# Graph attention: one matmul moved ahead of the node maxima, one accumulation moved between shift and scan

## The edit

Two moves within the loop body, and one more wait. On VectorE, the second accumulation of step n-2 (sums of the second four tiles) goes from ahead of the shift to behind it, ahead of the scan. On PE, the matmul that writes the negated scores into m_ps goes from just ahead of the eight matmuls that bring the node maxima to the edges to the head of the group that brings the running maxima to the nodes; there it waits for the previous shift, the last reader of m_ps. No instruction is added or removed apart from that wait.

```diff
@@ VectorE @@
                     if st.real():
                         dve.drain()
                         score(st, 1).then_inc(scored, 1)
-                    if st.real(-2):
-                        accumulate(st, 1)
                     if st.real(-1):
                         n = st.n(-1)
                         dve.wait_ge(brought, f.at(brought, n))
                         dve.wait_ge(weighed, f.at(weighed, n, back=1))
                         V.tensor_reduce(shift[:], m_ps.rearrange("p t c h -> p t h c"), AX.X, ALU.add).then_inc(shifted, 1)
+                    if st.real(-2):
+                        accumulate(st, 1)
                     if st.real():
                         n, r = st.n(), st.slot()
                         dve.wait_ge(s_turned, f.at(s_turned, n))
@@ TensorE @@
                         pe.wait_ge(topped, f.at(topped, n))
                         pe.wait_ge(hot_copied, f.at(hot_copied, n))
                         pe.wait_ge(fell, f.at(fell, n, back=1))
+                        pe.wait_ge(shifted, f.at(shifted, n, back=1))
+                        T_.matmul(m_ps[:, :, 3, :], minus_ident[:], sg[st.n_slot(2, -1)][:], start=True, stop=True)
                         if not first:
 
                             T_.matmul(top_ps, far[:], T.absent[:, ds(n * S, S)].unsqueeze(2).to_broadcast([P, S, HEADS]), start=True, stop=False)
@@
                         pe.wait_ge(merged, f.at(merged, n))
                         pe.wait_ge(shifted, f.at(shifted, n, back=1))
                         parts = high(mn[r][:].rearrange("p c a h -> p (c a h)")).rearrange("p c (a h) -> p c a h", a=2)
-                        T_.matmul(m_ps[:, :, 3, :], minus_ident[:], sg[st.n_slot(2, -1)][:], start=True, stop=True)
                         for t in range(S):
                             op = T_.matmul(m_ps[:, t, 0:3, :], to_edge[r][:, t * P:(t + 1) * P], parts[:, :, t // B, :], start=True, stop=True)
                         op.then_inc(brought, 1)
```

## The program it belongs to

```python
for l in range(L):
    ...
    q_dst = Q[dst]
    kt = _typed_transform(K[src], W_E[l], edge_type)
    scores = jnp.sum(q_dst * kt, axis=-1) / scale
    scores = scores * mu[l].T[edge_type]
    m = jax.ops.segment_max(scores, dst, num_segments=N)
    m = jnp.maximum(m, -1000000000.0)
    e = jnp.exp(scores - m[dst])
    s = jax.ops.segment_sum(e, dst, num_segments=N)
    w = e / (s[dst] + 1e-10)
    agg = jax.ops.segment_sum(V[src] * w[..., None], dst, num_segments=N)
    ...
```

## Where the time went without the edit

| | us |
|---|---|
| median of 3 runs | 11862.72 |
| lowest, highest | 11862.46, 11869.38 |
| the profiled execution's own time | 11873.01 |
| its span in the trace | 11871.3 |
| PE busy | 9119.7 (77%) |
| VectorE (DVE) busy | 7490.4 (63%) |
| GpSimd (POOL) busy | 6276.7 (53%) |
| ScalarE (ACT) busy | 3607.0 (30%) |

### One profiled run, no edit

How to read it: one execution, slowest core, us unless ns; L and a number is a source line. 1 busy time by engine, 2 the same in 40 slices (tenths; PEclk the granted TensorE clock), 3 DMA queues, 4 the chain that set the end, 5 groups by cost and what they waited for, 6 DMA issues and landing times. The chain is left out here.

```text
span 11871.3 us, 214078 instructions
## 1 busy us (share of the span) xinstructions
PE 9119.7 (77%) x59287; PEld 7648.1 (64%) x59287; DVE 7490.4 (63%) x16010; ACT 3607.0 (30%) x8325; POOL 6276.7 (53%) x6340
## 2 busy tenths in 40 slices
PE   0000768998797799998977999989268988999799
PEld 0000547777685577776855777768168888888687
DVE  6701668888665788886657888855556665544322
ACT  0000445555323455553234555532000000000122
POOL 0876756666456566664565666645157777000000
PEclk9999979999899899998998999989589999555799
DMA  1001466666313577773136777721222238211101
GB/s 36 19 2 47 149 174 197 199 197 196 95 47 114 175 205 206 206 205 82 46 126 179 205 207 205 205 69 43 79 49 34 35 34 33 37 39 40 40 29 44
DMA packets 887778, 1285.17 MB, mean 108 GB/s; under 512 B 322701, under 2 KB 617741, under 8 KB 886963
## 3 DMA queue, kind: packets, MB, share of 16 engines
q0 software_dynamic: 340992, 678.58, 24.0%
q1 hardware_dynamic: 485730, 552.53, 15.1%
q10 hardware_dynamic: 60880, 52.10, 1.3%
HBM read 1150.60 MB, written 299.18 MB: 122 GB/s over the span
## 5 line engine op out<-in xcount | busy, mean ns | idle before, releaser
L988 POOL DMA_INDIRECT attend_kv<-kv_table,attend_stage x2048 | 2043.2, 998 | 1031.2 <-issue 1001.7
L988 POOL DMA_INDIRECT attend_first_kv<-kv_table,attend_first_stage x1024 | 1021.5, 998 | 577.8 <-issue 554.8
L1616 POOL DMA_INDIRECT maxima_gb<-h_table,maxima_stage x1120 | 1065.5, 951 | 368.7 <-issue 326.4
L1676 PEld LDWEIGHTS maxima_spread_ps<-ident,maxima_gb 128*128 128x128 f32 x8960 | 1194.8, 193 | 42.8
L1676 PE MATMUL maxima_spread_ps<-ident,maxima_gb 128*128 128x128 f32 x8960 | 1197.1, 277 | 0.0
L1177 PE MATMUL attend_sums_ps<-attend_kv,attend_to_node 128*128 128x264 f32 x4096 | 1153.0, 429 | 31.6 <-DVE attend_kv L1105 21.1
L159 POOL DMA_INDIRECT gnn_edges<-gnn_rec_kept,gnn_pos_kept x832 | 887.6, 1067 | 281.8 <-issue 268.2
L1636 DVE TENSOR_REDUCE maxima_mt<-maxima_spread_ps 128x4 f32<-128x512 f32 x1120 | 701.4, 683 | 453.6 <-PE maxima_spread_ps L1676 380.7
L1177 PEld LDWEIGHTS attend_sums_ps<-attend_kv,attend_to_node 128*128 128x128 f32 x4096 | 793.0, 203 | 187.4 <-issue 48.7
L1167 PE MATMUL attend_q_ps<-attend_qs,attend_to_edge 128*128 128x256 bf16 x6144 | 838.6, 291 | 74.6 <-ACT attend_to_edge L1128 73.5
L1167 PEld LDWEIGHTS attend_q_ps<-attend_qs,attend_to_edge 128*128 128x128 bf16 x6144 | 627.7, 106 | 273.1 <-issue 110.7
(11 more groups left out here) (461 smaller groups left out, 19936.8 us busy)
## 6 DMA issues: line engine op xcount, KB each, us to landing
kv_table<-project_kp SPq DMA_DIRECT2D x100, 780.0 KB, 3.6
group_sums<-attend_acc SPq DMA_DIRECT2D x512, 132.0 KB
attend_to_edge<-gnn_rows SPq DMA_DIRECT2D x256, 256.0 KB
kv_table<-project_first_kp SPq DMA_DIRECT2D x50, 780.0 KB, 3.4
maxima_dst_rows<-gat_rows SPq DMA_DIRECT2D x140, 256.0 KB, 3.4
route_dst_rows<-gat_rows SPq DMA_DIRECT2D x140, 256.0 KB, 3.3
group_sums<-attend_first_acc SPq DMA_DIRECT2D x256, 132.0 KB, 1.9
attend_first_to_edge<-gnn_rows SPq DMA_DIRECT2D x128, 256.0 KB, 4.7
```

Source lines behind the costliest of these rows:

```text
L988: pool.indirect_dma_start(out=kv[r][:, t, :], out_offset=None, in_=k.KT, in_offset=bass.IndirectOffsetOnAxis(ap=stage[r][:, t:t + 1], axis=0),
L1616: pool.indirect_dma_start(out=gb[r][:, t, :], out_offset=None, in_=k.HT, in_offset=bass.IndirectOffsetOnAxis(ap=stage[r][:, t:t + 1], axis ...
L1676: op = nc.tensor.matmul(spread_ps[:, t, h * P:(h + 1) * P], gb[r][:, t, GW + h:GW + h + 1].to_broadcast([P, P]), k.ident[:], start=False, ...
```

## On the chip

The kernel now needs 1.0% less time.

The changed kernel took 11745.2 us (median; 11733.23 to 11757.05) against 11865.58 us for the kernel before (11862.46 to 11869.38, now the median of four runs): a ratio of 0.9898, 95% interval 0.9881 to 0.9916, or 120 us less. The time lies in the predicted range (11,740 to 11,850 us), near its lower end; the forecast gain was 73 us.

What follows compares the result with a forecast made beforehand. Prediction: VectorE, nearly gapless, sets undisturbed steps; PE is late in the others. 231 steps x 0.32 us = 74 us gained, nothing from the other 153, giving 11,790 us, range 11,740 to 11,850.

Steps and rivals of the forecast that it cites:

- The moved matmul: On PE, moved from just before L1207 to before the top matmuls: removes nothing from PE, results no later than needed.
- The forecast way to a slower time: Moved matmul delays the maxima, PE limits every step: 0.1 to 0.2 us more in 384 steps, about 11,920 us; slower 0.05.
- The exponential: ScalarE, L1147, 0.23 us: needs the accumulation too, would end near 5009.5, so takes little back.
- The gain of an undisturbed step: VectorE's chain: 0.41 us gap before the scan filled by the accumulation; 0.32 us gained in each of 231 steps.
- the number of disturbed steps: Steps where VectorE waits for PE before the shift: 98 + 55 = 153 of 384, expected to gain nothing.

## Afterwards

### Why the prediction was right, and which term was mis-sized

- **The main cause.** The steps are of two kinds: undisturbed ones, which VectorE's chain sets, and late ones (11.95 us or more), in which VectorE waits for PE ahead of the shift. In the chain VectorE stood idle for 0.41 us ahead of the scan, while PE transposed the scores behind the shift. The moved accumulation (0.48 us) fills that gap. The scan's waits fell from 173.6 to 19.6 us. Moving the accumulation alone gave the whole gain: 11746.77 us where the kernel before took 11876.17 us, a ratio of 0.9891, against 0.9898 with both moves (11745.2 from 11865.58 us). With the accumulation left out altogether the kernel took 11738.09 us (before: 11859.42), so nothing of it is left on the chain. With a copy of it in the same gap the kernel took 11982.57 us (before: 11876.17): the gap holds one. The shorter step is about half of the gain in the loop layers; the other half came from fewer disturbed steps.
- **The moved matmul.** The prediction said that it takes nothing off PE and that its results come in time. That was right: alone it gave 11890.39 us against 11876.17 us, a ratio of 1.0012 (1.0002 to 1.0022). The forecast way to a slower time, PE pushed over its limit for 0.1 to 0.2 us in each step, did not happen; the matmul's own price was 14 us moved alone, and none to be seen beside the moved accumulation.
- **The exponential.** ScalarE's exponential waits for the accumulation too, and was said to take little back. Right: in an undisturbed step of the changed kernel it starts at 5021.16, ends at 5021.39, and the weighting starts at 5021.47.
- **The gain of an undisturbed step**, forecast at 0.32 us, was 0.38 us in the loop layers (11.14 to 10.76) and 0.36 in the first (11.78 to 11.42). The gap was closed whole; the forecast had kept back some of it.
- **The term that was mis-sized: the number of disturbed steps.** The prediction took 153 of 384 steps, in which PE is late, as given, and 231 as gaining. The length of a late step in the loop layers indeed stayed (12.33 to 12.29 us), since the accumulation had been hidden there already. But their number fell from 103 to 70 (98 to 73 by the shift's waits for PE). The gain in the loop layers is then about 151 undisturbed steps x 0.38 = 57 us, 33 steps x (12.33 - 10.76) = 52 us for those that were no longer late, and 70 x 0.04 = 3 us; together 112 us, where 111.8 was measured. Nearly half of it is the term that the forecast had set to nothing. In the first layer 73 steps were to gain 0.32 us each, 23 us; it gave 16.9.
- **Why late steps became rarer.** In the loop layers all but one of them hold a stretch at 0.50 of PE's granted clock, which makes PE late for the shift. There the change took idle time from PE: its waits for the shift fell from 81.1 to 38.4 us and for the running maxima from 119.3 to 104.0. The first of the two came from the moved accumulation, and the fewer late steps with it: moved alone it left 42.1 and 119.5 us of these waits and 70 late steps, while the moved matmul alone left 78.0 and 102.3 us and 104 late steps. That PE's work in such a wait changes the number was shown directly: one more matmul of about half a microsecond per step, put where PE waited for the running maxima, left undisturbed steps at 10.73 us, cut the steps in which the shift waits for PE from 134 to 59, and took the kernel to 11639.6 us. The mean granted clock in 4,100 to 5,300 us was 0.94 before, 0.96 changed and 0.97 with the added matmul. The Trainium skill, page "TensorE: Matmul & The Clock Gate", section "What's actually happening", says that "the default state is throttled, and activity releases the throttle"; by that rule more work on PE can raise its clock, and these three clocks agree.
- **What stays open.** In the first layer the falls did not become rarer: 57 before and 61 after, and 55 against 61 waits of the shift, though PE's waits for the shift fell there too, from 71.2 to 56.0 us. No run told why. Nor was it shown whether idle time as such, its place in the step, or the work of the added matmul counts. That it is not PE's idle time in total is seen in the first layer: with the accumulation moved alone PE waited 41.5 us for the shift and 61.4 for the running maxima, and there were 60 falls; with the added matmul it waited 87.2 and 5.0 us, nearly as much together, and there were 24. Not tried was a matmul of the same size at a place where PE does not wait.

### What to carry to other kernels

Where an engine waits for a short answer to its own result, put an independent instruction of about that length between request and answer: 0.48 us of work went into a 0.41 us wait for nothing. Multiply such a gain only after asking which steps of the trace are disturbed and by what: a change that closes gaps may also change how often the disturbance comes. When steps alternate between two lengths, set the granted clock of short windows beside them before counting either kind as fixed.

### What the hardware showed

PE lost its clock while it was busy nearly all the time: 1096.69 us of 1,200 in the kernel before, with no single wait over about 0.7 us shortly ahead of a fall, and yet 42 falls to 0.50. Over the four kernels the falls in 4,100 to 5,300 us, a stretch of a loop layer, went with the time in which PE waited there: 48 with VectorE's chain lengthened (PE busy 1096.18 us), 42 before, 30 with the change (1125.46), 18 with the added matmul (1161.92). The busy times of the first two are alike, although the first ran fewer matmuls in the stretch (7796 against 7967 records): matmuls at the lower clock count as longer busy time, as the sums that took 2.71 us around a fall and 2.04 us at full clock. In the first layer, 1,700 to 3,100 us, the falls did not follow PE's busy time: 52 at 1256.36 us before, 57 at 1271.65 us with the change. Work whose result is thrown away made the kernel 100 us faster; useful work moved into the same wait was not tried.
